# A selective-scan mixer with a mixture of experts behind it: TensorE's products in other slots, a first chunk in an order of its own, and ten states instead of eight with a third tile on VectorE

### Which function is being tuned?

```python
# x: (2, 2048, 256); the mixer (state 16, inner width 512), then 16 experts with 256 tokens each
xz = layernorm(x) @ W_in
u, z = split(xz)
u = silu(causal_conv4(u) + conv_b)                       # depthwise, 4 taps
dt_in, B, C = split(u @ W_x)                             # 256, 16, 16 columns
dt = softplus(dt_in @ W_dt + b_dt)
h[t] = exp(dt[t] * A) * h[t-1] + dt[t] * B[t] * u[t]     # for each of 16 states
y = sum over states of h * C + u                         # D is all ones
x = x + (y * silu(z)) @ W_out
x = x + moe(layernorm(x))                                # rmsnorm, router, top 256 tokens of each expert, gelu
```

### Which lines change?

SPLIT grows from 8 to 10 states. MID, END and the evacuation slots are set anew, EVAC_M is gone, the banks alternate. The normalisation of the middle moves by one state. Chunk -1 gets its own order (FIRST, `first_chunk`): the convolution is evacuated straight through Silu, and dt and du are then made by VectorE (`first_steps`) instead of GpSimd. The tap matrices are built behind the first moments.

```diff
@@ -151,7 +151,7 @@
 
         VT = 2
         GT = TT - VT
-        SPLIT = (7, 8, 9, 10, 11, 12, 13, 14)
+        SPLIT = (5, 6, 7, 8, 9, 10, 11, 12, 13, 14)
         assert NS % NBB == 0 and NS % NCC == 0 and NS - 1 not in SPLIT
 
         def tiles_added(s):
@@ -171,27 +171,29 @@
 
 
         MID = [["uT0", "uT1"], [], ["yT0", "yT1"], ["cv0"],
-               ["cv1"], ["cv2"], ["cv3"], [],
-               ["dti1"], ["dt0"], ["dt2"], ["z0"],
-               ["xhT0", "xhT1"], ["z2"], ["rt1"], ["xnT0", "xnT1"]]
-        END = [["xi0"], ["xi1", "xi2"], ["yT2", "yT3"], ["out0", "xi3"],
-               ["out1"], ["out2"], ["out3"], ["dti0"],
-               ["bc"], ["ct", "dt1"], ["dt3"], ["z1"],
-               [], ["rt0"], ["z3"], []]
-        EVAC_A = [[], ["uT1", "xi0"], ["xi2"], ["yT2", "yT3"],
-                  ["out0", "xi3"], ["out1"], ["out2"], ["out3"],
-                  ["dti0"], ["bc"], ["ct", "dt1"], ["dt3"],
-                  ["z1"], ["xhT0"], ["z2", "rt0"], ["rt1", "z3"]]
-        EVAC_M = [["yT0"] if s == 2 else ["xhT1"] if s == 13 else [] for s in range(NS)]
-        EVAC_B = [["uT0"], ["xi1"], ["yT1"], ["cv0"],
-                  ["cv1"], ["cv2"], ["cv3"], [],
-                  ["dti1"], ["dt0"], ["dt2"], ["z0"],
-                  [], [], [], ["xnT0", "xnT1"]]
-        BANK = dict(uT0=0, uT1=1, xi0=0, xi1=1, xi2=0, yT0=1, yT1=0, yT2=1, yT3=0, cv0=1, out0=0, xi3=1,
-                    cv1=0, out1=1, cv2=0, out2=1, cv3=0, out3=1, dti0=0, dti1=1, bc=0, dt0=1, ct=0, dt1=1,
-                    dt2=0, dt3=1, z0=0, z1=1, xhT0=0, xhT1=1, z2=0, rt0=1, rt1=0, z3=1, xnT0=0, xnT1=1)
+               ["cv1"], ["cv2"], ["out1"], ["cv3"],
+               [], ["dti1"], ["dt0"], ["dt2"],
+               ["z0"], ["xhT0", "xhT1"], ["rt0"], ["xnT0", "xnT1"]]
+        END = [["xi0"], ["xi1", "xi2", "xi3"], ["yT2", "yT3"], [],
+               ["out0"], [], ["out2"], ["out3"],
+               ["dti0"], ["bc"], ["ct", "dt1"], ["dt3"],
+               ["z1"], ["z2"], ["z3", "rt1"], []]
+        EVAC_A = [[], ["uT1", "xi0"], ["xi2", "xi3"], ["yT2", "yT3"],
+                  ["cv0"], ["cv1", "out0"], ["cv2"], ["out2"],
+                  ["out3"], ["dti0"], ["bc"], ["ct", "dt1"],
+                  ["dt3"], ["z0", "z1"], ["z2"], ["z3", "rt1"]]
+        EVAC_B = [["uT0"], ["xi1"], ["yT0", "yT1"], [],
+                  [], [], ["out1"], ["cv3"],
+                  [], ["dti1"], ["dt0"], ["dt2"],
+                  [], ["xhT0", "xhT1"], ["rt0"], ["xnT0", "xnT1"]]
+        FIRST = ["xi0", "xi1", "cv0", "xi2", "cv1", "xi3", "cv2", "cv3", "dti0", "dti1", "bc", "dt0", "dt1", "dt2",
+                 "dt3", "ct", "z0", "z1", "z2", "z3", "xnT0", "xnT1"]
+        BANK = dict(uT0=0, uT1=1, xi0=0, xi1=1, xi2=0, xi3=1, yT0=0, yT1=1, yT2=0, yT3=1, cv0=0, cv1=1, out0=0, cv2=1,
+                    out1=0, out2=1, cv3=0, out3=1, dti0=0, dti1=1, bc=0, dt0=1, ct=0, dt1=1, dt2=0, dt3=1, z0=0, z1=1,
+                    xhT0=0, xhT1=1, z2=0, rt0=1, z3=0, rt1=1, xnT0=0, xnT1=1)
+        BANK_FIRST = {name: k % 2 for k, name in enumerate(FIRST)}
         ORDER = [name for s in range(NS) for name in MID[s] + END[s]]
-        assert ORDER == [name for s in range(NS) for name in EVAC_A[s] + EVAC_M[s] + EVAC_B[s]]
+        assert ORDER == [name for s in range(NS) for name in EVAC_A[s] + EVAC_B[s]]
 
         def kind_of(name):
             return name.rstrip("0123456789")
...
@@ -418,17 +421,17 @@
                                 c_times_h(q - 1, NS - 2 + s)
                             if units and s >= 2:
                                 c_times_h(q, s - 2)
-                            if post and s == 9:
+                            if post and s == 10:
                                 pool.wait_ge(aggr_mid, p * TT + TT)
                                 pool.tensor_scalar(nt_mid[:, 0, :], mv_mid[:, :, 1], 1.0 + EPS, EPS * EPS, ALU.mult,
                                                    ALU.add).then_inc(norm_mid, 1)
-                            if post and s == 10:
+                            if post and s == 11:
                                 newton(nt_mid, mv_mid, guess_mid, p * 2 + 2, norm_mid, p * 7 + 1)
                             if ahead and s == 10:
                                 pool.wait_ge(aggr_in, c * TT + TT)
                                 pool.tensor_scalar(nt_in[:, 0, :], mv_in[:, :, 1], EPS, None, ALU.add
                                                    ).then_inc(norm_in, 1)
-                            if pre and s in (13, 14):
+                            if units and pre and s in (13, 14):
 
                                 k = s - 13
                                 half = slice(2 * k, 2 * k + 2)
...
@@ -437,7 +440,7 @@
                                                    ).then_inc(dt_ready, 1)
                             if ahead and s == 12:
                                 newton(nt_in, mv_in, guess_in, c * 2 + 2, norm_in, c * 7 + 1)
...
@@ -508,6 +511,9 @@
                     act.wait_ge(carry_zeroed, 3)
 
                     def chunk(q):
+                        if q == -1:
+                            first_chunk(q)
+                            return
                         units, post, pre, ahead = flags_of(q)
                         par = q % 2
                         nxt = 1 - par
@@ -528,67 +534,86 @@
 
                             for name in wanted(EVAC_A[s], q):
                                 evacuate(q, name)
-                            if s == 7 and (pre or units):
+                            if s == 8 and units:
 
                                 act.preload_act_table_set(SILU_SET)
                                 if pre:
-                                    evacuated(act, q, "cv0")
+                                    evacuated(act, q, "cv2")
                                     evacuated(act, q, "cv3")
                                     act.activation(u[:], u[:], ACT.Silu).then_inc(u_ready, 1)
-                                if units:
-                                    evacuated(act, q - 1, "z2")
-                                    evacuated(act, q - 1, "z3")
-                                    act.activation(zg[par][:], zg[par][:], ACT.Silu).then_inc(zg_ready, 1)
+                                evacuated(act, q - 1, "z2")
+                                evacuated(act, q - 1, "z3")
+                                act.activation(zg[par][:], zg[par][:], ACT.Silu).then_inc(zg_ready, 1)
                                 act.preload_act_table_set(LOG_SET)
-                            if post and s == 9:
-                                act.wait_ge(norm_mid, p * 7 + 1)
-                                act.activation(nt_mid[:, 1, :], nt_mid[:, 0, :], ACT.Ln).then_inc(guess_mid, 1)
-                                act.wait_ge(guess_mid, p * 2 + 1)
-                                act.activation(nt_mid[:, 2, :], nt_mid[:, 1, :], ACT.Exp, scale=-0.5
-                                               ).then_inc(guess_mid, 1)
                             if pre and s == 5:
-                                keep_tail(a, nxt)
-                            if ahead and s == 11:
-
-                                act.wait_ge(norm_in, c * 7 + 1)
-                                act.activation(nt_in[:, 1, :], nt_in[:, 0, :], ACT.Ln).then_inc(guess_in, 1)
-                                act.wait_ge(guess_in, c * 2 + 1)
-                                act.activation(nt_in[:, 2, :], nt_in[:, 1, :], ACT.Exp, scale=-0.5).then_inc(guess_in, 1)
+                                keep_tail(q, a, nxt)
+                            if post and s == 10:
+                                guess(norm_mid, p, nt_mid, guess_mid)
+                            if ahead and s == 10:
+                                guess(norm_in, c, nt_in, guess_in)
+                            if ahead and s == 14:
+                                normalise_in(c, (2, 3))
+
+                            if units:
+                                decay(q, par, s, 2)
+                            if post and s == 11:
+                                normalise_mid(q, p, (0, 1))
                             if pre and s == 12:
-                                softplus_exp(q, a, 0)
+                                softplus_log(a, 0)
                             if pre and s == 13:
                                 softplus_log(a, 1)
-
-                            if units:
-                                decay(q, par, s, 2)
-                            for name in wanted(EVAC_M[s], q):
-                                evacuate(q, name)
-                            if post and s == 10:
-                                normalise_mid(q, p, (0, 1))
-                            if post and s == 11:
-                                normalise_mid(q, p, (2, 3))
-                            if pre and s == 12:
-                                softplus_log(a, 0)
                             if units:
                                 decay(q, par, s, 3)
 
```

(111 more changed lines are left out.)

### What did one profiled run look like?

How to read it: one execution, slowest core, us unless ns; L and a number is a source line. 1 busy time by engine, 2 the same in 40 slices (tenths; PEclk the granted TensorE clock), 3 DMA queues, 4 the chain that set the end, 5 groups by cost and what they waited for, 6 DMA issues and landing times. The chain is left out here.

```text
span 1342.4 us, 16302 instructions
## 1 busy us (share of the span) xinstructions
PE 1050.2 (78%) x5447; PEld 705.5 (53%) x5449; DVE 1098.5 (82%) x1438; ACT 794.6 (59%) x1420; POOL 1043.8 (78%) x555
## 2 busy tenths in 40 slices
PE   4858877887998799699869868886756524899996
PEld 2325445544654564465446445544644413688885
DVE  1029899799989988998998899789999188799995
ACT  2255675576568657756855775675564210588884
POOL 0069899989989997998899899879996010578884
PEclk9889988998999899899999999997866756899998
DMA  3021122122222212222221221121121060477762
GB/s 115 2 71 57 50 67 73 59 66 79 75 75 81 66 58 77 78 72 68 67 90 59 65 80 59 49 91 64 59 75 49 32 251 0 151 233 243 248 180 32
DMA packets 72902, 116.34 MB, mean 87 GB/s; under 512 B 11722, under 2 KB 50292, under 8 KB 68596
## 3 DMA queue, kind: packets, MB, share of 16 engines
q1 hardware_dynamic: 65396, 106.38, 23.8%
q0 software_dynamic: 7168, 8.66, 3.4%
q10 hardware_dynamic: 256, 0.26, 0.1%
HBM read 101.64 MB, written 13.37 MB: 86 GB/s over the span
## 5 line engine op out<-in xcount | busy, mean ns | idle before, releaser
L894 DVE TENSOR_TENSOR_SCAN h<-dx,carry,h 128x512 f32<-128x512 f32 x512 | 633.7, 1269 | 120.1 <-POOL h L457 78.7
L457 POOL TENSOR_TENSOR h<-du,bb 128x2048 f32<-128x2048 f32 x128 | 580.7, 4537 | 1.6
L634 ACT ACTIVATE dx<-dt,a_sb 128x512 f32<-128x512 f32 x512 | 348.3, 688 | 205.2 <-DVE h L894 201.8
L729 PE MATMUL hT<-ident,h 128*128 128x128 f32 x1280 | 209.4, 301 | 145.6 <-DVE h L894 120.4
L729 PEld LDWEIGHTS hT<-ident,h 128*128 128x128 f32 x1280 | 157.8, 153 | 251.8 <-DVE h L894 177.3
L467 POOL TENSOR_TENSOR h<-h,cc 128x1024 f32<-128x1024 f32 (+1 forms) x128 | 233.1, 1821 | 37.5 <-ACT carry L628 36.9
L866 DVE SCALAR_TENSOR_TENSOR y<-hT,c_tok,y 128x512 f32<-128x512 f32 x296 | 215.0, 728 | 25.9 <-PE hT L729 25.8
L828 PE MATMUL mm<-conv,tap_diag 128*128 128x512 f32 x256 | 117.0, 600 | 2.1 <-ACT u L681 1.7
L747 PE MATMUL acc<-ident,h 128*128 128x128 f32 x768 | 112.9, 287 | 6.6 <-POOL h L467 6.6
L828 PE MATMUL mm<-u,w_x_sb 128*128 128x512 f32 (+1 forms) x192 | 99.5, 669 | 17.5 <-ACT u L537 17.5
L747 PEld LDWEIGHTS acc<-ident,h 128*128 128x128 f32 x768 | 95.5, 150 | 24.6 <-issue 13.4
(11 more groups left out here) (204 smaller groups left out, 1676.2 us busy)
## 6 DMA issues: line engine op xcount, KB each, us to landing
bb<-b_scratch SPq DMA_DIRECT2D x128, 256.0 KB, 3.4
raw<-in_L_ffn_fc_weight_dram SPq DMA_DIRECT2D x32, 1024.0 KB, 7.4
cc<-b_scratch SPq DMA_DIRECT2D x128, 128.0 KB, 2.9
x_in<-in_L_attn_inputs_dram SPq DMA_DIRECT2D x8, 512.0 KB, 4.7
x_res<-in_L_attn_inputs_dram SPq DMA_DIRECT2D x8, 512.0 KB, 4.8
out_dram<-x_res SPq DMA_DIRECT2D x8, 512.0 KB, 4.0
xhat_dram<-xhat SPq DMA_DIRECT2D x8, 512.0 KB, 4.0
b_all<-in_L_ffn_fc_bias_dram SPq DMA_DIRECT2D x1, 2048.0 KB, 19.0
```

The lines of the kernel that those rows point to most:

```text
L457: pool.tensor_tensor(h[ring(q, s)][:], du[par][:], bb[s % NBB][:].unsqueeze(1).broadcast_to([P, IB, TC]), ALU.mult).then_inc(db_ready, 1)
L634: act.activation(dx[i % 2][:], dt[par][:, i, :], ACT.Exp, scale=a_sb[:, i, s:s + 1]).then_inc(da_ready, 1)
L729: last = pe.transpose(hT[(n - 1) % 2][:, i * P:(i + 1) * P], h[ring(q, s)][:, i, t * P:(t + 1) * P], ident[:])
L894: dve.tensor_tensor_scan(h[ring(q, s)][:, i, :], dx[i % 2][:], h[ring(q, s)][:, i, :], carry[:, par, s, i:i + 1], ALU.mult, ALU.add).then_ ...
```

### How long did it take before?

| what | us |
|---|---|
| time, median of 3 runs (lowest, highest) | 1341.93 (1341.72, 1342.88) |
| the profiled execution's own time | 1344.18 |
| its span in the trace | 1342.4 |
| VectorE busy | 1098.5 (82%) |
| TensorE matmuls busy | 1050.2 (78%) |
| GpSimd busy | 1043.8 (78%) |
| ScalarE busy | 794.6 (59%) |

### What happened to the run time?

The edit saved 3.8% of the run time.

The changed kernel takes 1290.8 us (1289.75 to 1294.88), the kernel before beside it 1342.4 us; the ratio is 0.962, 95% interval 0.9596 to 0.9643, so 51.6 us less. The profiled execution took 1289.93 us with a span of 1288.2 us, 54.2 us under the span before.

What follows compares the result with a forecast made beforehand. The first h on GpSimd bounds the start; nearly full VectorE and GpSimd bound the chunks, which one waits changing with the state. 1342 less 35 (start) less 24 (chunks) gives 1283 us, range 1266 to 1303.

Steps and rivals of the forecast that it cites:

- The sign: Whole kernel: faster by over 0.2% with a chance of 0.95, within 0.2% 0.02, slower 0.03.
- the start: Before the first scan: it comes near 58 us, some 35 us earlier, all of it on the path.
- the chunks: Eight chunks: later cv evacuation removes most decay waits, 3 us a chunk of 5.5 counted, some 24 us.
- both terms of the sum: Whole kernel: 35 us less from the start and 24 us less over eight chunks, taken from 1342 us.
- the reason given for the second: Chunks: cv evacuated a state later removes most of ScalarE's product waits (47.0 us) and VectorE's decay waits (29.8).
- the count of TensorE's work: Start: eight conv matmuls take 3.67 us, so the 24 matmuls of xi and cv need about 11 us.
- From u to du: Start: this stretch falls from 37.4 us to 18 to 20, losing z products, their wait and GpSimd's dt and du.
- the place of the evacuation: Chunks: new slots evacuate cv a state later, so most of VectorE's 5.5 us a chunk of decay waits should go.
- The two split states: Chunks: two more split states cost VectorE 2 x 0.73 us a chunk and spare GpSimd 2 x 1.1.
- The other side: Chunks: waits only move, turned states come later, each chunk grows 5 us, ending near 1347 us; slower given 0.03.

### Why the forecast total held, and where its steps did not

The forecast was 1283 us with a range of 1266 to 1303; the kernel took 1290.8 us. The sign, the range and the two places of the gain, the start and the chunks, held; both terms of the sum were off, one up and one down, and the reason given for the second was the wrong one. That the total came within 8 us is in part luck: the start gave 11 us less than forecast, the chunks about 4 more.

**The main cause.** Two parts make the gain. The first chunk in its own order, without the other changes, took the kernel from 1343.0 to 1319.2 us. The new slots took off 25.3 us more (1293.9 us with both, the split states left at eight), and most of that is TensorE's load: with a convolution product and an output product put back into each of states 3 to 6 the changed kernel took 1310.5 us, 19.7 more. With both products a state needs 7.34 us of TensorE, where GpSimd needs 6.8 and VectorE 6.1, and as TensorE works in order the next turned state, or the next evacuation, comes late. In the traces these four states together last 29.8 us in each of the six middle chunks before, 28.3 with the products put back and 25.4 in the changed kernel, each time within 0.3 us of TensorE's busy time in them. In the last chunk, which makes no convolution, they last 25.3 us in all three.

**The start, forecast 35 us, was 23.9.** The step that failed is the count of TensorE's work: eight matmul records in 3.67 us were taken for eight of the program's 24 matmuls for the input projection and the convolution, which gave about 11 us. The page has 256 such records for the convolution, where eight chunks with four products of four taps are 128 matmuls: each shows as two records. The 24 are 48 records, and at 3.60 us for eight they fill 21.6 us, not 11. So u stood at 41.6 us, forecast near 33. From u to du took 24.9 us, forecast 18 to 20: the products dti, bc and dt alone fill 17.8 us of it on TensorE (10.66 and 7.13), and VectorE's dt and du with the waits between them another 5.8, so the forecast had room for little more than the first of these. Between du and the first scan lay 5.8 us, of which 4.7 are the first h on GpSimd and 1.1 decays that came late, because ScalarE was busy with z and the next input. In all the first scan came 20.8 us earlier, at 72.3 us and not near 58. Of the 3 us that the start is worth beyond that, the trace shows 2.3 in chunk 0 (117.5 us from first scan to first gating instead of 119.8), where VectorE waited 2.3 us for turned states instead of 4.4 while TensorE's granted clock was 0.94 instead of 0.87.

**The chunks, forecast 24 us, gave about 28** (51.6 less 23.9; in the traces 5.3 us in each of the six middle chunks and nothing in the first and the last, where the forecast had 3 in each of eight). The step that failed is the cause. The profile before said that VectorE waited 29.8 us for decays and ScalarE 47.0 for convolution products, and the forecast took the place of the evacuation, a state later, for what mattered. Evacuating cv0 to cv2 early again, with the products left spread, cost 5.9 us by the medians (1296.7 against 1290.8, the intervals of the two ratios just overlap; the mean chunk grew from 114.9 to 116.1). With the products put back into states 3 to 6, evacuating them late instead of early gave nothing: 1310.5 us either way. There the wait only moved from ScalarE's decays (VectorE waits 1.2 us for them) to the turned states (30.7 us). The wait named in the profile was the place where TensorE's lateness came to light first.

**The two split states** were taken for a balance of 1.5 us a chunk more on VectorE against 2.2 less on GpSimd. On the kernel before they cost 2.4 us (ratio 1.0018, 1.0008 to 1.0027): GpSimd's time became its own waiting. On the new slots they seem to give 3 us by the medians, 1.6 by the ratios, with VectorE's waits for h at 10.8 us instead of 18.4, but the intervals overlap; that they help there is not settled by the times.

**The other side**, that the waits only move and a chunk grows by 5 us, did not come: with the products spread, state 5, which has a convolution product, took 6.54 us instead of 7.34, and VectorE's idle time fell from 10.9 to 4.2 us in a chunk.

The Trainium skill, "Perfetto Trace Analysis", section "Optimization Strategy", says that a kernel can have regimes whose most contended engine differs, and that a gap is followed back to the instruction that ends it. This trace agrees on the first (TensorE 7.34 of 7.34 us in a state before, with VectorE at 6.11; VectorE 24.9 and TensorE 25.1 of 25.4 us in states 3 to 6 once those are thinned), and here one step back was too few: behind ScalarE stood TensorE.

What stays open: the kernel with the products put back is still 8.7 us faster than the one with the new start alone (1310.5 against 1319.2). In the traces its states 3 to 6 are 1.5 us shorter in each of the six middle chunks (28.3 against 29.8), and the input product xi3 no longer stands in state 3. But this move, the middle normalisation a state later, the late states and the two split states were not tried apart.

### What carries over to other kernels?

In a software pipeline with engines that work in order, add up each engine's work per slot, not per chunk: TensorE, busy for 78% of the whole, was the pace of four slots out of sixteen. A wait names the last link; before a change is priced by it, follow it until an engine is found that is not waiting. And check what one record is, by counting records against the program's calls, before a duration is multiplied.

### What did the hardware show beside?

The clock of TensorE fell in the start of the kernel before. Windows of 47.2 to 51.1 and 51.1 to 57.0 us there, then of the changed kernel's 17.6 to 23.6 and 41.7 to 52.4 (the third number from the end is the granted clock):

```profile
47.20:51.10 3.90, 0.00 (x0) 0.00 (x0) 0.00 (x0) 3.85 (x4) 0.00 (x0) 0.85 0.00 0
51.10:57.00 5.90, 5.87 (x7) 2.50 (x8) 0.00 (x0) 1.28 (x1) 0.00 (x0) 0.52 0.00 0
```

```profile
17.60:23.60 6.00, 6.00 (x9) 2.57 (x10) 1.79 (x8) 2.02 (x3) 0.23 (x1) 1.00 0.31 87
...
41.70:52.40 10.70, 10.67 (x25) 3.84 (x25) 0.00 (x0) 2.84 (x5) 1.18 (x6) 1.00 0.01 2
```

After 3.9 us without a matmul the clock was near half (0.52, the 1.2 GHz level) and the 24 records of dti and bc took 13.47 us; in the changed kernel the gap is 0.82 us, the clock stays at 1.00, and they take 10.66. So 2.8 us of the earlier start are clock. The Trainium skill, "TensorE: Matmul & The Clock Gate", section "Why this matters for your kernels", advises against idle gaps between bursts of matmuls for this reason, and the trace agrees.

Not explained: the first eight records of the changed kernel took 6.13 us, the next eight 3.60, though the granted clock reads 1.00 for both. No run here tells whether the clock shown is right at the very start.
